# A decoder layer on one core: the keys and values of the cross attention for all batches up front, kept in device memory

### What does this kernel compute?

```
# x [16, 100, 512], ctx_512 [16, 361, 128]; heads: self 32 (8 for keys), cross 16 of 32
x = layernorm(x + self_attention(x))          # causal, rotary, grouped heads
q = x @ Wq.T
k, v = split(ctx @ Wkv_expand.T, 2)           # needs ctx and weights alone
s = q k^T / sqrt(32), causal                  # so only the first 100 rows of ctx count
x = layernorm(x + (softmax(s) v) @ Wout.T)
x = layernorm(x + top2_of_8_experts(x))       # each expert 512 -> 512
```

### Which lines change?

Context, keys and values of four batches (a "quad") are now handled at once, in steps 0 and 1. The keys are made already turned (the weights are the stationary operand), so the four turns and the copy ahead of them go. High and low keys and plain values are written to device memory (`xk_rows`, 6.4 MB, and `xv_rows`, 3.2 MB) through buffers that later serve the self attention's probabilities, the cross attention's probabilities, x1 and the landing of weights. Each round then loads its keys and values. The output weights are loaded later, the weights for keys and values and the second xT earlier.

```diff
+QUAD = 4
+QUADS = B // QUAD
+KEYS = 2 * D * T // P
...
+            keys_flat = [w_landing[:, 2 * KC * D:2 * KC * D + QUAD * KEYS], probs_full[:].rearrange("p g j t -> p (g j t)")]
...
 # SyncE
+                def save_values(g):
+                    sp.wait_ge(values_even, 2 * g + 2)
+                    sp.wait_ge(values_odd, 2 * g + 2)
+                    for n in range(QUAD):
+                        sp.dma_start(xv_rows[QUAD * g + n], values_out[QUAD * (g % 2) + n]).then_inc(values_saved[g % 2], 16)
+                def load_keys(b):
+                    sp.wait_ge(stx_done, b)
+                    sp.dma_start(xkT[:].rearrange("p s c t -> p (s c t)").bitcast(F32), xk_rows[b]).then_inc(xk_loaded, 16)
+                def load_values(b):
+                    sp.wait_ge(pvx_done, b)
+                    sp.dma_start(xv[:].rearrange("t h d -> t (h d)"), xv_rows[b]).then_inc(xv_loaded, 16)
...
+                    if it == 0:
+                        for g in range(QUADS):
+                            save_values(g)
+                        sp.wait_ge(keys_saved[0], 16 * QUADS // 2)
+                        load_weight("xq", w_xq)
+                        sp.wait_ge(values_saved[1], 16 * B // 2)
+                        load_weight("xo", w_xo)
...
 # ScalarE
+                def high_keys(g):
+                    act.wait_ge(keys_done, g + 1)
+                    if g >= 2:
+                        act.wait_ge(keys_saved[g % 2], 16 * (g // 2))
+                    copy(keys_out[g % 2][:, :, 0].bitcast(F32R), banks[:, 0:XC, 0:QUAD * T].rearrange("p c (b t) -> p b c t", b=QUAD))\
+                        .then_inc(keys_high, 1)
+                def save_keys(g):
+                    act.wait_ge(keys_high, g + 1)
+                    act.wait_ge(keys_low, g + 1)
+                    nc.scalar.dma_start(xk_rows[QUAD * g:QUAD * (g + 1)].rearrange("b p c -> p b c"),
+                                        keys_flat[g % 2].rearrange("p (b c) -> p b c", b=QUAD)).then_inc(keys_saved[g % 2], 16)
...
+                    if it == 1:
+                        high_keys(1)
+                        save_keys(0)
...
+                    if it == 1:
+                        for g in range(1, QUADS):
+                            even_values(g, 0)
+                            even_values(g, 2)
+                            if g + 1 < QUADS:
+                                high_keys(g + 1)
+                            if g == 2:
+                                split_weight("o")
+                            save_keys(g)
...
                         act.wait_ge(st_done, 2 * b + 1)
+                        if b == 0:
+                            for n in range(2):
+                                act.wait_ge(keys_saved[n], 16 * QUADS // 2)
                         exp_self(0)
...
-                        copy(xk_tok[:], G[1][0:T, :]).then_inc(xk_copied, 1)
-                        copy(xv[:], G[2][0:T, :].rearrange("t (h d) -> t h d", d=XD)).then_inc(xv_copied, 1)
-                        copy(xkT_hi[:], G[3][:, 0:XC * T].rearrange("p (c t) -> p c t", c=XC)).then_inc(xkt_high, 1)
...
 # VectorE
+                        low_keys(0)
+                        odd_values(0, 3)
+                        for g in range(1, QUADS):
+                            low_keys(g)
+                            if g == 3:
+                                split_weight("o")
+                            odd_values(g, 1)
+                            odd_values(g, 3)
...
-                        low_chunks(xkT_lo, G[3], xkT_hi).then_inc(xkt_split, 1)
...
 # TensorE
+                def quad_keys(g):
+                    if g == 0:
+                        pe.wait_ge(w_ready, w_order["xkv"] + 1)
+                    pe.wait_ge(ctx_low, g + 1)
+                    pe.wait_ge(keys_low, g)
+                    for m in range(XC):
+                        cols = slice(m * P, (m + 1) * P)
+                        last = three_passes(SC[m][:, 0:QUAD * T], w_hi["xkv"][:, 0, cols], w_lo["xkv"][:, 0, cols], ctx_hi[g], ctx_lo[g])
+                    last.then_inc(keys_done, 1)
+                def quad_values(g, n):
...
+                    three_passes(G[3 if n % 2 == 0 else 1][0:T, :], ctx_hi[g][:, now], ctx_lo[g][:, now],
+                                 w_hi["xkv"][:, 0, D:2 * D], w_lo["xkv"][:, 0, D:2 * D]).then_inc(values_done, 1)
...
-                        three_passes(G[1][0:T, :], cT_hi[:], cT_lo[:], w_hi["xkv"][:, 0, 0:D], w_lo["xkv"][:, 0, 0:D]).then_inc(xk_done, 1)
...
+                    if it == 1:
+                        for g in range(1, QUADS):
+                            if g > 1:
+                                quad_keys(g)
+                            for n in range(QUAD):
+                                quad_values(g, n)
...
+                    if it == 0:
+                        quad_keys(0)
+                        quad_values(0, 0)
+                        quad_values(0, 1)
...
-                        three_passes(G[2][0:T, :], cT_hi[:], cT_lo[:], w_hi["xkv"][:, 0, D:2 * D], w_lo["xkv"][:, 0, D:2 * D]).then_inc(xv_done, 1)
...
-                        transposed(G[3], xk_tok).then_inc(xkt_done, 1)
```

More of the change, by code:

```diff
@@ L82, in build_decoder @@
         x_split = sem("x_split")
-        ctx_loaded = sem("ctx_loaded")
-        c_high = sem("c_high")
-        c_split = sem("c_split")
+        ctx_loaded = [sem(f"ctx_loaded{n}") for n in range(2)]
+        ctx_high = sem("ctx_high")
+        ctx_low = sem("ctx_low")
+        keys_done = sem("keys_done")
+        keys_high = sem("keys_high")
+        keys_low = sem("keys_low")
+        values_done = sem("values_done")
+        values_even = sem("values_even")
+        values_odd = sem("values_odd")
+        xk_loaded = sem("xk_loaded")
+        xv_loaded = sem("xv_loaded")
+        keys_saved = [sem(f"keys_saved{n}") for n in range(2)]
+        values_saved = [sem(f"values_saved{n}") for n in range(2)]
         xres_ready = sem("xres_ready")
@@ L246, in asb @@
                 return sb(name, shape, dt, attn)
-            weights = [("qkv", w_qkv, KC, QKVW), ("o", w_o, KC, D), ("xkv", w_xkv, 1, 2 * D),
+            weights = [("qkv", w_qkv, KC, QKVW), ("xkv", w_xkv, 1, 2 * D), ("o", w_o, KC, D),
                        ("xq", w_xq, KC, D), ("xo", w_xo, KC, D)]
             w_order = {name: i for i, (name, *_) in enumerate(weights[1:])}
-            w_hi, w_lo, landing, at = {}, {}, {}, 0
+            w_hi, w_lo, landing = {}, {}, {}
+            landing_at = {"qkv": 0, "xkv": KC * QKVW, "o": 0, "xq": 2 * KC * D, "xo": KC * D}
             for n, _, kc, m in weights:
[L253 to L256, removed]
+                landing[n] = w_landing[:, landing_at[n]:landing_at[n] + kc * m].rearrange("p (c m) -> p c m", c=kc)
             def place_weights(names):
@@ L329, in build_decoder, with flat @@
             oxT_lo = asb("oxT_lo", [P, KC, T], F32R)
+            def flat(t):
+                return t[:].rearrange("p c t -> p (c t)")
+            after_keys = 2 * KC * D + QUAD * KEYS
+            ctx_in = [oT[:], recip[:], flat(x2T), w_landing[:, after_keys:after_keys + QUAD * T]]
+            ctx_hi = [flat(t) for t in (oT_hi, x1T_hi, xqT_hi, oxT_hi)]
+            ctx_lo = [flat(t) for t in (oT_lo, x1T_lo, xqT_lo, oxT_lo)]
+            keys_flat = [w_landing[:, 2 * KC * D:2 * KC * D + QUAD * KEYS], probs_full[:].rearrange("p g j t -> p (g j t)")]
+            keys_out = [t.rearrange("p (b s c t) -> p b s c t", b=QUAD, s=2, c=XC) for t in keys_flat]
+            xprobs_flat = xprobs[:].rearrange("k n h q -> k (n h q)")
+            values_out = [x1_rows[0][:], x1_rows[1][:], xprobs_flat[:, 0:D], xprobs_flat[:, D:2 * D],
+                          xprobs_flat[:, 2 * D:3 * D], x2_rows[1][:, 0:D], xq_tok[:], w_landing[0:T, KC * QKVW:KC * QKVW + D]]
             gate_in = asb("gate_in", [P, KC, E])
@@ L434, in _ @@
                             sp.dma_start(dst[:], src).then_inc(rope_loaded, 16)
+                load_weight("xkv", w_xkv)
+                load_ctx(0)
+                load_xT(1)
                 for dst, src in ((ident, ident_c), (bias_o, b_o), (select_in, select_c), (causal_in, causal_c), (causal_t_in, causal_t_c), (cross_select_in, cross_select_c), (route_in, route_c)):
                     sp.dma_start(dst[:], src).then_inc(const_loaded, 16)
+                for g in range(1, QUADS):
+                    load_ctx(g)
                 load_xin(0)
-                load_ctx(0)
-                for n, src, _, _ in weights[1:-1]:
-                    load_weight(n, src)
                 sp.wait_ge(qkv_ready, KC)
-                load_weight("xo", w_xo)
+                load_weight("o", w_o)
                 for dst, src in ((gate_in[:], w_gate.rearrange("(c p) e -> p c e", p=P)), (ids[:], expert_ids_c),
@@ L445, in _ @@
                     sp.dma_start(dst, src).then_inc(gate_loaded, 16)
-                for it in range(B):
-                    if it >= SPLIT_FROM - 1:
+                for it in range(B + 2):
```

(111 more changed lines are left out.)

119 lines of the change are left out of this document (36 added, 83 removed).

### Where does the old version spend its time?

The page is one execution under the profiler, slowest core; times in us unless marked ns, Lnnn a source line. Parts: engine busy times, 40 slices in busy tenths (PEclk is TensorE's granted clock), DMA queues, the critical chain, the costliest instruction groups (busy, mean ns, idle before and its releaser), DMA issues.

```text
span 698.5 us, 14810 instructions
## 1 busy us (share of the span) xinstructions
PE 611.4 (88%) x5571; PEld 440.8 (63%) x5571; DVE 469.3 (67%) x877; ACT 289.7 (41%) x535; POOL 296.4 (42%) x339
## 2 busy tenths in 40 slices
PE   3588999999999999999999999998886779999600
PEld 2446667676776767667676766766554668888500
DVE  4566677787787778777787777777754474555355
ACT  4355243545535555453554625354221223333214
POOL 2132133333365453645646364332221465777424
PEclk9659999999999999999999999999985899999955
DMA  8400301213042524325153141036089466555295
GB/s 279 141 7 21 126 16 26 85 27 101 13 160 98 209 81 152 149 98 191 56 207 120 54 161 40 14 139 251 26 344 412 127 218 204 174 165 158 104 363 200
DMA packets 40807, 96.32 MB, mean 138 GB/s; under 512 B 16377, under 2 KB 16762, under 8 KB 37378
## 3 DMA queue, kind: packets, MB, share of 16 engines
q1 hardware_dynamic: 33954, 63.44, 27.7%
q0 software_dynamic: 5632, 15.16, 6.3%
q10 hardware_dynamic: 1152, 16.78, 5.8%
HBM read 60.15 MB, written 39.26 MB: 142 GB/s over the span
## 4 chain that ended last, share of the span: by engine, by line
PE 72%; POOL 9%; DVE 6%; DMA 4%; issue 3%; ACT 3%; SPq 2%; ACTq 0%; POOLq 0%
PE banks L240 15%; PE banks L241 14%; PE banks L242 14%; POOL w_landing L751 5%; PE banks L1147 4%; PE banks L1111 4%; PE banks L1121 3%; POOL xg_rows L766 2%; PE banks L1131 2%; PE banks L1214 2%; PE banks L1378 2%; PE banks L1141 2%; PE banks L1137 2%; PE banks L1221 2%; PE banks L1174 2%
## 5 line engine op out<-in xcount | busy, mean ns | idle before, releaser
L836 DVE TENSOR_REDUCE row_max<-banks 100x16 fp32r<-100x1600 f32 x32 | 58.3, 1821 | 17.9 <-PE banks L1131 17.9
L240 PE MATMUL banks<-ew,xsT_hi 128*128 x128 | 54.3, 424 | 0.7 <-POOL columns L787 0.4
L892 DVE RECIPROCAL recip<-banks 128x400 f32<-128x400 f32 x16 | 42.5, 2658 | 17.1 <-PE banks L1214 17.1
L240 PE MATMUL banks<-w_qkv_hi,xT_hi 128*100 128x512 f32 (+1 forms) x128 | 45.7, 357 | 6.8 <-DVE w_qkv_lo L820 6.8
L241 PE MATMUL banks<-ew,xsT_hi 128*128 x128 | 51.3, 400 | 0.0
L744 POOL TENSOR_TENSOR k_parts<-qk,k_parts 100x128 fp32r<-100x128 f32 x32 | 15.6, 510 | 83.6 <-ACT k_parts L508 83.6
L242 PE MATMUL banks<-ew,xsT_lo 128*128 x128 | 51.0, 398 | 0.0
L655 ACT ACTIVATE probs<-banks 100x800 f32<-100x800 f32 x64 | 50.1, 837 | 2.0 <-PE banks L1141 1.2
L681 ACT ACTIVATE ys<-ys,gate 128x512 f32<-128x512 f32 x32 | 23.2, 724 | 65.9 <-DVE ys L1085 63.6
L778 POOL TENSOR_TENSOR ys<-xs,w_landing 128x512 f32<-128x512 f32 x32 | 41.4, 1294 | 11.1 <-DMA yt_rows<-ys,target 6.0
L735 POOL TENSOR_TENSOR rot_c<-qk,cos_t 100x640 f32<-100x640 f32 x16 | 25.5, 1594 | 45.2 <-DVE qk L921 34.4
(11 more groups left out here) (229 smaller groups left out, 1727.5 us busy)
## 6 DMA issues: line engine op xcount, KB each, us to landing
ew_rows<-w_landing SPq DMA_DIRECT2D x16, 1024.0 KB, 5.4
ew<-ew_rows ACTq DMA_DIRECT2D x8, 2048.0 KB, 12.8
xs<-xg_rows SPq DMA_DIRECT2D x32, 264.0 KB, 3.1
w_landing<-in_w_exp SPq DMA_DIRECT2D x8, 1024.0 KB, 5.5
xT_in<-in_xT SPq DMA_DIRECT2D x16, 200.0 KB, 4.2
xin<-in_x SPq DMA_DIRECT2D x16, 200.0 KB
first<-yt_rows SPq DMA_DIRECT2D x12, 256.0 KB, 6.0
second<-yt_rows SPq DMA_DIRECT2D x12, 256.0 KB, 6.0
```

Of the source, the lines that this page charges most:

```text
L240: nc.tensor.matmul(out, a_hi, b_hi, start=first, stop=False)
L836: return v.reduce_max(dst, scores4.rearrange("q s (j k) -> q s j k", j=J), AX_X)
L892: v.reciprocal(xrecip[:], G[0][:, 0:XC * T]).then_inc(xrecip_done, 1)
```

### How fast was the old version?

| | before |
|---|---|
| time, median of 3 runs (all) | 699.96 us (699.15 to 700.5) |
| profiled execution, its span | 700.26 us, 698.5 us |
| TensorE (PE) busy over the span | 611.4 us, 88% |
| VectorE (DVE), ScalarE (ACT), GpSimd (POOL) | 469.3, 289.7, 296.4 us |
| PE busy in 0 to 10, 10 to 20, 20 to 30 us | 3.21, 4.21, 4.89 us |
| PE busy in 200 to 300 us, granted clock | 99.26 us, 1.00 |

### Did it help?

Slower: a run takes 2.7% more time than it did.

The changed kernel takes 718.55 us (median of 4 runs, 715.54 to 723.35) against 699.77 us: ratio 1.0274, interval 1.0214 to 1.0334. It is slower, by 2.7%.

The account below looks back on a forecast made before the run. TensorE, busy over 99% between about 100 and 500 us, was taken to bound the rounds. 700 us less 27 from the rounds plus 18 at the start gave 691 us, range 677 to 708.

Parts of the forecast that it names:

- 27 us back from the rounds: In the 16 rounds: TensorE loses passes, key turns and waits, 38 us at most, of which about 25 to 30 return.
- 18 us paid at the start: Before the first self-attention exponent: making and saving keys and values up front costs net 12 to 25 us, say 18.
- the overlap: At the start: three to four quad links from about 25 us put the first self-attention exponent near 55 us.
- the saves would be what the exponent waits for: At the start: the first self-attention exponent (36.57 us before) must wait until all 6.4 MB of keys are saved.
- The landing of a quad: Saves at the start: a quad's 1.6 MB takes some 8 us to land, an estimate from 5.4 us per megabyte.
- The premise: Between about 100 and 500 us: TensorE, busy over 99%, bounds the rounds; removing its work shortens them if nothing fills the gap.
- waits that the passes had hidden: Each round, between the turn of x1 and the query projection: a wait hidden by value passes, 0.5 to 0.8 us.
- slower case: Saves run one after another, first exponent at 70 us, hidden waits eat half the round's gain: 710 us; slower given 0.26.
- the wait for the context's low part: In the rounds: TensorE stops waiting for the low part of the context, 7.7 us over 8 rounds.
- The earlier load of the second batch's x: At the start: loading the second xT earlier, whose landing held the start until 24.4 us, gives perhaps 3 us back.

### Why was the prediction wrong?

It forecast 691 us (677 to 708): 27 us back from the rounds, 18 us paid at the start. Measured were 718.55 us. In the profiled runs the rounds gave back 14.7 us and the start took 30.5; both terms failed, and both toward a longer time.

- **The main cause: the keys and values of batches 4 to 15 (quads 1 to 3) stand in TensorE's order in front of everything that step 1 does.** With these three quads left out the kernel took 692.1 us, 0.9847 of the kernel before on the same chip (701.67), and the first exponent of the cross attention came at 79.5 us instead of 106.4. That is 26.9 of the start's 30.5 us. Their saves went with them in that run, but with the quads kept and only a quarter of the data written the kernel still took 716.9 us, 1.0205 of the kernel before, where all of it made 1.0274; the two intervals overlap.
- **The step that failed at the start is the overlap.** The prediction let the quads' chain, saves included, end near 55 us and put the first exponent of the self attention there, as if step 1's own work were done by then. The quads left TensorE's order at 57.5 us, close to that, but step 1's scores stand behind them: from the first scores to the exponent it took another 10.8 us (10.0 before), and the exponent came at 68.5 us instead of 35.8. That the saves would be what the exponent waits for failed too: the wait ahead of the exponent was 0.90 us for TensorE's scores, and the last save, issued at 54.97, needed at most 9.2 us. The landing of a quad was rightly sized (medians of 6.6 and 7.6 us; 8 were said); with a quarter written the chain of the quads was only 2.1 us shorter.
- **What the chain is made of.** The links are not saves. A quad's turn of 7.24 us is about 4.1 us of copies (high copy 1.5 us and low part 1.8 us, both from the one set of banks for keys, then a value copy of 0.6 to 0.7 us) and 3.1 us of matmuls. Three quads took 28.6 us of TensorE's order, in which it was busy 19.7. With two of three passes left out on top of the smaller saves they fell from 26.7 to 20.7 us, at a lower granted clock (0.66 against 0.88). So a quad still took about 6 us when two thirds of its matmuls were gone; how copies and matmuls would share the time at an equal clock stays open.
- **The rounds' gain was half of what was said.** The premise was that an engine busy over 99% bounds the rounds, so that work taken from it shortens them. The prediction took 1.9 us a round from TensorE (passes 1.4, turns 0.5) and 7.7 us of waits, 38 us in all, and put 0.5 to 0.8 us a round down to waits that the passes had hidden. That term was too small: three waits of TensorE's weight loads that the kernel before doesn't have come to 1.46 us a round, and TensorE is busy 97.21 of 100 us instead of 99.26. The prediction saw one such place, the query projection behind the value passes. The key passes at the head of a step hid another: ScalarE's exponents of the cross attention, on which the sums behind them wait (6.9 us in 14 rounds). With the six passes of a round put back on unused data a round grew by 0.54 us, not by their 1.38, so 0.84 us of this work had cost nothing. The rest of what the rounds gave back, 7.2 us, came with the copies, turns and waits, for which the prediction had counted 15.5 us (16 times 0.49, and 7.7).
- **So the change moved work from a place where some 60% of its passes were free to one where it is paid.** Before, keys and values ran while TensorE would have waited for ScalarE and VectorE; up front next to nothing of step 1 ran beside them.
- **Its slower case was added up wrong.** It put the first exponent at 70 us, half of the round's gain lost, and said 710 us. From its own terms this is about 717 us (700, and 33.4 for the exponent's delay from 36.57, less 3 for the earlier load of the second batch's x and 13.5 for half of 27). The exponent did come at 68.5 us and the rounds did give back 14.7, but by the quads' place in TensorE's order and not by saves one after the other, so that this number comes close is luck.
- **Right:** that the wait for the context's low part goes. The loads of keys and values in each round, to which it gave no price, stay off the path: no wait of TensorE in the rounds is put down to them. The earlier load of the second batch's x was worth 1.8 us, not 3 (its high copy at 22.6 instead of 24.4 us), and the first exponent shows nothing of it.

### What carries over to other kernels?

Before moving work ahead of a pipeline, ask what it filled: a busy share of 99% says that an engine has something to do, not that each piece of it sets the pace. What stands up front is paid unless the engine's order has it behind what can already run; price it as the chain through its one buffer, copies and matmuls together, and not by the bytes, and add what the next step still has to do behind it. Here the same groups of four batches spread over later rounds, or behind step 1's scores, would be the thing to try; that was not tried.

### What did the runs show of the hardware?

A gain at the start can be lost to the clock. With only a quarter of the keys and values written, the first self exponent came 5.5 us earlier than in the changed kernel, yet the first cross exponent only 1.3 us. In 70 to 80 and 90 to 100 us the granted clock was 0.50 and 0.76 in that run, 0.56 and 1.00 in the changed kernel. The same 24 matmuls of sums and values, from each kernel's chain of waits, and the window of just that stretch (span, us and instructions of PE, PEld, DVE, ACT, POOL, then granted clock, DMA share, GB/s), with a quarter written:

```profile
96.88 4.16 PE banks L1240 x24
```

```profile
96.88:101.04 4.16, 4.16 (x28) 1.30 (x27) 1.83 (x1) 0.00 (x0) 0.00 (x0) 0.50 1.31 455
```

and in the changed kernel:

```profile
100.74 2.15 PE banks L1240 x24
```

```profile
100.74:102.90 2.16, 2.16 (x28) 0.83 (x27) 1.83 (x1) 0.00 (x0) 0.00 (x0) 1.00 1.33 442
```

4.16 us is the pace at 1.2 GHz, 2.15 the pace at 2.4 GHz. Shortly before, TensorE had stood waiting for ScalarE's copies, and for the same times in both runs (timeline of TensorE, with a quarter written, then the changed kernel):

```profile
92.90 0.56 PE L1204 MATMUL banks<-ident,xq_tok 100*128 100x100 f32 x4 [0.47 <-ACT xq_tok L544]
94.75 1.29 PE L1252 MATMUL banks<-causal,ident_r 100*100 100x400 f32 x4 [1.29 <-ACT xqT_hi L544]
```

```profile
97.42 0.56 PE L1204 MATMUL banks<-ident,xq_tok 100*128 100x100 f32 x4 [0.45 <-ACT xq_tok L543]
99.27 0.98 PE L1252 MATMUL banks<-causal,ident_r 100*100 100x400 f32 x4 [1.29 <-ACT xqT_hi L543]
```

The Trainium skill, "TensorE: Matmul & The Clock Gate", section "What's actually happening", says that the gate follows how busy the engine has been of late. The trace agrees so far that the fall to 1.2 GHz stands behind waits. But the same waits brought it in one run and not in the other, so they alone don't settle it, and no run here shows what does. The run with six passes a round put back on unused data fell as well (the 24 matmuls took 4.16 us); the other two, with quads 1 to 3 left out and with one pass of three, did not (2.15 us in both). An earlier milestone in one execution of a start like this is therefore not yet an earlier round.
